# Graph attention: a score product frees its own PSUM buffer, VectorE makes other message tiles, merge goes ahead of decoding, rows are freed in other parts

### Which function is being tuned?

```python
# N = 3125 nodes, E = 50000 edges, HIDDEN = 512, NH = 8 heads, DH = 64
deg = maximum(segment_sum(ones(E), dst, N), 1)
h = relu(layernorm(x))
q = (h @ Wq + bq).reshape(N, DH, NH);  k = (h @ Wk + bk).reshape(N, DH, NH)
scores = einsum('edh,edh->eh', q[src], k[dst])
attn = exp(scores - segment_max(scores, src)[src]);  attn = attn / segment_sum(attn, src)[src]
msgs = attn[:, None, :] * k[dst]
x = x + segment_sum(msgs, src, N).reshape(N, 512) @ Wo + bo
h = relu(layernorm(x))
agg = segment_sum(h[src], dst, N) / deg[:, None]
x = x + h @ W1.T + b1 + agg @ W2.T + b2
```

### Which lines change?

A score product carries the increment of `wide_free`, where VectorE's queue waited for the product and then incremented it. VectorE makes message tiles 2 to 4 instead of 0 to 2. It does the merge of the former chunk ahead of the decoding of the next. The parts in which rows are gathered and freed become 5, 4, 4, 4 tiles instead of 3, 4, 5, 5, in the aggregation too, and GpSimd gathers two parts (nine tiles, before seven) ahead of its one-hot.

```diff
-        PARTS = [(0, 3), (3, 4), (7, 5), (12, CT - 12)]
+        PARTS = [(0, 5), (5, 4), (9, 4), (13, CT - 13)]
...
-        MT = 3
+        DVE_T = (2, 5)
+        ACT_N = CT - (DVE_T[1] - DVE_T[0])
         TT = 12
+
+        def act_made(t):
+            return t + 1 if t < DVE_T[0] else t + 1 - (DVE_T[1] - DVE_T[0])
...
@@ ScalarE, one
-                messages(g, b, MT, 8, act_msg_ready)
+                messages(g, b, 0, DVE_T[0], act_msg_ready)
+                messages(g, b, DVE_T[1], 10, act_msg_ready)
                 act.wait_ge(whole_turned, g + 1)
                 act.activation(whole_T, whole_turn, ACT.Copy).then_inc(whole_kept, 1)
-                act.wait_ge(act_msg_ready, g * (CT - MT) + 7 - MT)
+                act.wait_ge(act_msg_ready, g * ACT_N + act_made(8))
                 act.sem_inc(at["rows_free"][1], 1)
-                messages(g, b, 8, EARLY, act_msg_ready)
+                messages(g, b, 10, EARLY, act_msg_ready)
                 act.wait_ge(at["acc_ready"], g + 1)
-                messages(g, b, EARLY, 13, act_msg_ready)
-                act.wait_ge(act_msg_ready, g * (CT - MT) + 12 - MT)
+                messages(g, b, EARLY, 14, act_msg_ready)
+                act.wait_ge(act_msg_ready, g * ACT_N + act_made(12))
                 act.sem_inc(at["rows_free"][2], 1)
-                messages(g, b, 13, CT, act_msg_ready)
+                messages(g, b, 14, CT, act_msg_ready)
                 window_out(g, b)
-                act.wait_ge(act_msg_ready, (g + 1) * (CT - MT))
+                act.wait_ge(act_msg_ready, (g + 1) * ACT_N)
                 act.sem_inc(at["rows_free"][3], 1)
@@ TensorE, add_messages
-                elif t >= MT:
-                    pe.wait_ge(act_msg_ready, g * (CT - MT) + t - MT + 1)
-                elif t == 0:
+                elif t == DVE_T[0]:
                     pe.wait_ge(msg_ready, g + 1)
+                elif not DVE_T[0] < t < DVE_T[1]:
+                    pe.wait_ge(act_msg_ready, g * ACT_N + act_made(t))
@@ VectorE, attend
-                decode(at, g + 1, 1 - b, i + b, 5, 4)
                 merge_former(g, b, i)
+                decode(at, g + 1, 1 - b, i + b, 5, 4)
                 dve.wait_ge(msgs_free, g + 1)
-                messages(g, b, [(0, MT)], msg_ready)
+                messages(g, b, [(DVE_T[0], DVE_T[1] - DVE_T[0])], msg_ready)
...
-                        made.append(st.mark(dve.tensor_tensor(prod[:, n % 3, 0:k * D], wide[n % 2][:, 0:k * D],
-                                                              rows[:, b, t0:t0 + k, :].rearrange("p t d -> p (t d)"), ALU.mult)))
+                        dve.tensor_tensor(prod[:, n % 3, 0:k * D], wide[n % 2][:, 0:k * D],
+                                          rows[:, b, t0:t0 + k, :].rearrange("p t d -> p (t d)"), ALU.mult).then_inc(wide_free, 1)
                     if n == 1:
                         dve.wait_ge(msg_ready, g + 1)
+                        hold(dve, "dve", act_msg_ready, g * ACT_N + DVE_T[0])
                         dve.sem_inc(at["rows_free"][0], 1)
                     if n > 0:
                         t0, k = Q_GROUPS[n - 1]
-                        st.seen(made[n - 1])
-                        dve.sem_inc(wide_free, 1)
+                        hold(dve, "dve", wide_free, g * len(Q_GROUPS) + n + 2)
```

More of the change, by code:

```diff
@@ L226, in build @@
         EARLY = sum(SEG)
-        assert len(SEG) == len(Q_GROUPS) and MT <= EARLY
+        assert len(SEG) == len(Q_GROUPS) and DVE_T[1] <= EARLY
         passed = {n: sem(f"{n}_passed") for n in ("sp", "pool", "dve", "pe")}
@@ L1202, in attend @@
             def attend(g, b, i):
-                st = Steps(at["step"], g, 2 * len(Q_GROUPS) + 10)
+                st = Steps(at["step"], g, len(Q_GROUPS) + 10)
+                merge_former(g, b, i)
                 decode(at, g + 1, 1 - b, i + b, 5, 4)
-                merge_former(g, b, i)
                 dve.wait_ge(msgs_free, g + 1)
-                messages(g, b, [(0, MT)], msg_ready)
-                made, summed = [], []
+                messages(g, b, [(DVE_T[0], DVE_T[1] - DVE_T[0])], msg_ready)
+                summed = []
                 for n in range(len(Q_GROUPS) + 1):
```

### What does the profiler show before the change?

The page is one execution under the profiler, slowest core; times in us unless marked ns, Lnnn a source line. Parts: engine busy times, 40 slices in busy tenths (PEclk is TensorE's granted clock), DMA queues, the critical chain, the costliest instruction groups (busy, mean ns, idle before and its releaser), DMA issues.

```text
span 2078.2 us, 24030 instructions
## 1 busy us (share of the span) xinstructions
PE 1652.0 (79%) x5635; PEld 955.7 (46%) x5635; DVE 1426.2 (69%) x2720; ACT 948.9 (46%) x3673; POOL 1141.2 (55%) x1322
## 2 busy tenths in 40 slices
PE   0388883079888888898988884776699999999998
PEld 0134331056666666666666663332244444444443
DVE  9899997789889898888988881444433444334441
ACT  6111110349999999999999993222000000000000
POOL 2000000278788787878878750000677777777772
PEclk9989996579999999999999996999799999999999
DMA  3222212264656556565555631333677777777773
GB/s 126 56 63 74 64 61 84 77 188 135 190 162 190 162 168 188 161 192 163 172 172 165 193 98 38 115 121 113 199 221 214 223 212 216 218 216 209 205 209 95
DMA packets 129602, 318.42 MB, mean 153 GB/s; under 512 B 38126, under 2 KB 38376, under 8 KB 129446
## 3 DMA queue, kind: packets, MB, share of 16 engines
q0 software_dynamic: 70240, 229.93, 38.2%
q1 hardware_dynamic: 59206, 86.80, 13.4%
HBM read 280.81 MB, written 35.86 MB: 152 GB/s over the span
## 4 chain that ended last, share of the span: by engine, by line
PE 35%; DVE 29%; DMA 17%; issue 13%; SPq 2%; DVEq 1%; POOL 1%; ACT 0%; another core or an unknown queue 0%; PEld 0%; POOLq 0%; ACTq 0%
PE sums L710 11%; PE wide L738 8%; PE sums L801 8%; DMA nodes<-x 7%; PE wide L666 7%; DMA node<-h2tab 5%; DVE arena L940 4%; DVE arena L939 4%; DMA out<-node 4%; DVE nodes L1228 2%; DVE nodes L1174 1%; DVE nodes L1219 1%; POOL arena L449 1%; DVE node L1117 1%; DVE q_win L1035 1%
## 5 line engine op out<-in xcount | busy, mean ns | idle before, releaser
L534 ACT ACTIVATE nodes<-arena,nodes 128x64 f32<-128x64 f32 x2840 | 682.7, 332 | 0.0
L449 POOL DMA_INDIRECT arena<-ktab,idx x425 | 424.2, 998 | 182.9 <-issue 116.3
L449 POOL DMA_INDIRECT arena<-h2tab,idx x425 | 443.6, 1044 | 140.5 <-issue 134.5
L666 PE MATMUL wide<-w_sb,node 128*125 128x512 f32 x1000 | 478.4, 628 | 38.2 <-DVEq L1051 34.7
L710 PE MATMUL sums<-nodes,oh 128*125 128x260 f32 x1768 | 464.5, 405 | 38.1 <-DVE nodes L1174 38.1
L710 PEld LDWEIGHTS sums<-nodes,oh 128*125 128x125 f32 x1768 | 340.7, 198 | 114.4 <-DVE nodes L1174 49.9
L801 PE MATMUL sums<-arena,oh 128*125 128x512 f32 x850 | 374.0, 598 | 7.5 <-DMA arena<-h2tab,idx 7.4
L738 PE MATMUL wide<-q_win,node 125*128 125x512 bf16 x1275 | 311.3, 382 | 9.9 <-issue 9.9
L666 PEld LDWEIGHTS wide<-w_sb,node 128*125 128x125 f32 x1000 | 193.2, 200 | 269.9 <-issue 259.0
L614 ACT ACTIVATE node<-wide 128x500 f32<-128x500 f32 x51 | 28.9, 586 | 583.1 <-PE wide L787 582.9
L1219 DVE TENSOR_TENSOR nodes<-wide,arena 128x1024 f32<-128x1024 f32 (+1 forms) x225 | 258.7, 1159 | 12.2 <-PE wide L738 11.5
(11 more groups left out here) (185 smaller groups left out, 1236.0 us busy)
## 6 DMA issues: line engine op xcount, KB each, us to landing
node<-node_tab SPq DMA_DIRECT2D x27, 531.2 KB
q_win<-qtab SPq DMA_DIRECT2D x26, 375.0 KB
qtab<-q_win SPq DMA_DIRECT2D x25, 375.0 KB
arena<-ktab,idx POOLq DMA_INDIRECT x425, 5.5
arena<-h2tab,idx POOLq DMA_INDIRECT x425, 4.6
node<-h2tab SPq DMA_DIRECT2D x26, 250.0 KB
nodes<-x SPq DMA_DIRECT2D x1, 6250.0 KB
ktab<-node SPq DMA_DIRECT2D x25, 250.0 KB
```

What stands on the lines that cost most here:

```text
L449: gp.indirect_dma_start(rows[:, b, t, :], None, tab, bass.IndirectOffsetOnAxis(ap=idx[:, b, t:t + 1], axis=0)).then_inc(s["rows_in"][b][PA ...
L534: last = act.activation(msgs[:, t, h // HH, h % HH * DH:(h % HH + 1) * DH], rows[:, 1 - b, t, h * DH:(h + 1) * DH], ACT.Copy, scale=den_in ...
L666: last = pe.matmul(out, ncol[:, b, c, :], w_sb[:, w, c, :], start=start and c == 0, stop=stop and c == KC - 1)
```

### How fast was the old version?

| | |
|---|---|
| median of 3 runs | 2081.39 us (2078.34 to 2083.1) |
| profiled execution | 2080.06 us, span 2078.2 us |
| TensorE busy | 1652.0 us (79%) |
| VectorE busy | 1426.2 us (69%) |
| ScalarE busy | 948.9 us (46%) |
| GpSimd busy | 1141.2 us (55%) |

### What was expected?

VectorE was taken to bound the attention loop, 32.48 us a chunk. Merge first +25 us less 8 us of product waits gave +17, less 3 in the aggregation: 2081 + 17 - 3 = 2095 us, range 2076 to 2110.

### Did it help?

The edit cost 1.2% of the run time.

The changed kernel takes 2105.17 us (median of 10 runs, 2098.85 to 2109.6) against 2080.77 us before (10 runs): a ratio of 1.0115, with a 95% interval of 1.0097 to 1.0133. It is 24 us slower. The profiled execution took 2111.21 us, a little more than each of these ten, with a span of 2109.4 us, 31.2 us more than before.

What follows compares the result with a forecast made beforehand.

Steps and rivals of the forecast that it cites:

- the merge ahead of the decoding: Attention loop: VectorE waits for the last four tiles' sums, decoding follows; messages 1.1 us later over 23 chunks, +25 us.
- the early release of the PSUM buffers by the products: Attention loop: TensorE can start score matmuls earlier; saves the products' waits for TensorE, 8.2 us, 0.37 us a chunk.
- The one-hot: GpSimd in the attention loop: nine gathers ahead instead of seven, 2.5 us more; still ends ahead of its use.
- The aggregation: TensorE's waits for gathered rows, 7.5 us in all: a last part of four tiles instead of five saves about 3 us.

### Why was the prediction right in its direction and where its steps missed?

The forecast was 2095 us, slower, with a range of 2076 to 2110 us; measured were 2105 us. The loss was forecast as 14 us and was 24 us. Its main cause was seen. That the total still lay in the range is in part luck: a gain of the products larger than forecast, about 14 us, was offset by a cost of the one-hot, 7 to 10 us, that the forecast did not have.

**The main cause: the merge ahead of the decoding.** The forecast said that the decoding used to fill the time in which VectorE would otherwise wait for TensorE's last four tiles, and that with the merge first VectorE waits and the decoding then follows behind. That held. In the changed kernel VectorE waited for those sums in all 23 chunks looked at, 35.4 us in all, and its messages started 5.34 us behind the end of the softmax instead of 4.01. With only the decoding put ahead of the merge again the ratio to the kernel before went from 1.0115 to 0.9963: about 32 us, more than the whole loss.

**The size of that term was too small.** Taken were 1.1 us a chunk and 25 us, from two chunks whose sums ended at 722.92 and 754.78 us. The mean rise was 1.33 us, 32 us. In 20 of the 24 chunks the messages started 5.01 us behind the softmax end, 1.0 us later than the mean before, so there the term held. In the other four it was 6.53 to 7.12 us, and these four add the missing 8 us. They are TensorE's clock: over the last sums it was 0.50 of full speed in three of them, with 3.38 us of wait each, and 0.66 in the fourth, with 2.80 us. One of them, below a chunk at nearly full clock (PE, PEld, DVE, ACT, POOL busy, then the clock):

```profile
760.50:765.00 4.50, 4.50 (x23) 3.71 (x23) 1.99 (x8) 2.54 (x12) 3.43 (x4) 0.96 0.74 243
827.50:832.00 4.50, 4.35 (x12) 3.43 (x13) 1.94 (x7) 2.82 (x13) 3.29 (x5) 0.50 0.73 235
```

```profile
834.00 0.16 DVE L1191 TENSOR_TENSOR den<-den,sums 125x8 f32<-125x8 f32 x1 [3.38 <-PE sums L715]
```

In each chunk TensorE stands idle some 2.4 us, until VectorE's scans are done, and then adds six tiles. The lower clock follows in both of these chunks, but at another place: over the two tiles at 757.00 to 760.50 us (clock 0.56) in the first, and in the second less over those two (0.69 from 824.70 to 827.40 us) and fully over the last four, which VectorE waits for. The Trainium skill, "TensorE: Matmul & The Clock Gate", section "What's actually happening", says that the clock has two levels and that idleness lowers it; these rows, with 0.50 behind an idle stretch, agree. Such stretches were there before too, but then VectorE was decoding meanwhile. In ten of the 24 chunks before, the clock over the last sums was 0.81 to 0.93, and VectorE did not wait. In the one chunk at 0.50 it did, for less:

```profile
461.74 0.16 DVE L1186 TENSOR_TENSOR den<-den,sums 125x8 f32<-125x8 f32 x1 [1.88 <-PE sums L710]
```

The order took away the slack that hid the mild ones and nearly half of the worst. With the merge first as the only change the ratio was 1.0211, 45 us: there TensorE also waited 51.7 us for VectorE's late messages (30.1 us before) and its mean clock over the last sums was 0.76 instead of 0.92.

**The products: a gain, for the wrong reason.** The forecast gave 8 us to the early release of the PSUM buffers by the products. Products that free their buffers, as the only change, made no difference: ratio 1.0007 (0.9989 to 1.0024), with 10.1 us of product waits left. The waits did go, from 8.2 to 1.4 us, and the stretch from first product to first scan fell by 0.60 us a chunk, 14 us. But with the decoding first and the release put back in VectorE's queue that stretch was still 19.62 us, against 19.48 with the self-freeing products and 20.15 before. So about a fifth of it is the release's. The forecast put the other message tiles at nothing and gave no reason but that TensorE has slack. Before, TensorE waited 30.1 us between 520 and 1290 us for VectorE's messages ahead of tiles 0 and 1, which ScalarE makes now. In the changed kernel one wait of 3.5 us is left of them, and TensorE instead waits for the products to free its buffers:

```profile
PE wide L743 <- DVE nodes L1224: 38.2, 22, 2.0
```

So it is far enough ahead for the products not to wait. The listed waits were also too small a measure, 0.37 us a chunk for a stretch that shrank by 0.60. No run parted the message tiles from the parts of the rows, so how the gain divides between those is not shown. That before no wait of a product ended with a gather (11.5 us of them ended with TensorE in the whole program, 0.4 us with VectorE) speaks for the message tiles.

**The one-hot: a cost that was put at nothing.** The forecast asked only whether the one-hot would end ahead of its use. It did, but it ran over VectorE's scan and flags: the scan took 0.70 us instead of 0.44 and the stretch behind it 0.30 us more a chunk. With the one-hot behind five gathers instead of nine, the changed kernel went from a ratio of 1.0115 to 1.0069, about 10 us, and the scan back to 0.44 us. With the decoding first, the same step led from 0.9963 to 0.9915. The Trainium skill, "SBUF — State Buffer", section "Who interferes with whom", states that a VectorE instruction with two SBUF inputs contends with a GpSimd instruction that reads SBUF. The scan has two such inputs and the one-hot reads SBUF, and the trace agrees for this scan, 0.26 us longer. It does not for the one right behind it, which also has two SBUF inputs: beside the same one-hot it took 0.44 us, no more than before (0.44 to 0.50). That the one-hot's place costs the time is shown by the runs; by which path it does so is not.

**The aggregation: no gain.** 3 us were forecast from a last part of four tiles. TensorE's waits for gathered rows were 7.3 us instead of 7.5, and from the first chunk's result to the last the stage took 573.2 us (1520.9 to 2094.1) instead of 570.4 (1492.5 to 2062.9).

Summed up by the means of a chunk: +1.33 at the merge, +0.30 behind the scan, -0.60 in the products, +0.09 in the rest, 1.12 us in 24 chunks, 27 us of the profile's 31.

### What carries over to other kernels?

Work that stands between the start of another engine's last piece and the use of its result is a cushion: before it is moved behind the wait, take the end of that piece over all rounds, the slow-clocked ones too, not from two of them. Where the engine that bounds shares something with a helper engine, ask not only whether the helper ends in time but what it now runs over. And a release that comes earlier is worth nothing until the waiter is held by it: here the same wait went away with other message tiles and parts of the rows.

### What did the runs show of the hardware that was not expected?

- A scan of 128x136 on VectorE took 0.44 us beside GpSimd's gathers and 0.70 us while GpSimd made the one-hot; a pair of short operations on the flags took 0.64 us there instead of 0.37. A second scan of the same shape, between them, took 0.44 us beside the same one-hot.
- With only two calls in another order, TensorE's mean granted clock over the last four tiles' sums went from 0.92 to 0.76. TensorE's waits for VectorE's messages grew from 30.1 to 51.7 us in the same kernel; that these idle stretches are what lowered the clock is a reading, which no run tested by itself.
- A wait listed as 8.2 us in 22 pieces hid more: the products' stretch shrank by 0.60 us a chunk when it went, since short gaps between VectorE's operations are not listed as waits. From a reduction's start to the next product's it was 1.23 us before with no wait listed (728.60 to 729.83), and 1.12 us in the changed kernel (772.22 to 773.34).
